# A chunked delta-rule block: state, correction and U as moving operands, block-diagonal operands placed by DMA

## What was changed

`sblk`, `ub` and the masked copies `kblk`, `kqm`, `kjb` are no longer written by VectorE. The state (two PSUM banks, 32 columns per unit), R and U become the moving operands; K and Q (`kqb`), T (`tblk`), the transposed P (`pblk`), the transposed K (`kjb`) and the Gram operand (`gk`) are stationary, placed on the diagonal of zeroed buffers by DMA from SyncE. `kqb`, `tblk`, `kjb`, `pblk` have one buffer each, `gk` two. The state is split once per half chunk with a parity mask; V comes transposed with its bias added on TensorE; the output is transposed back by VectorE. KS and QS, which were one product, become two. The order on every engine is rearranged.

```diff
+        def sp_gram_blocks(sp, a, k, r):
+            if r == 0:
+                sp.wait_ge(kn_split, a + 1)
+            if r >= 2:
+                sp.wait_ge(*ra.on_filled(f"G{r - 2}{KT - 1}", a))
+            for q in range(Q4):
+                for hh in range(HH):
+                    hp = slice(q * C + hh * E, q * C + (hh + 1) * E)
+                    sp.dma_start(gk[hp, r % 2, hh, :, :, q, :]...).then_inc(gk_loaded[r % 2], 16)
+        def sp_kq_blocks(sp, c, k, r):
+            sp.wait_ge(u_filled, c * G4 + r)
+            for q, hp in quads():
+                sp.dma_start(kqb[hp, :, :, :, q, :]..., kq[hp, k, r, ...]...).then_inc(kqb_loaded, 16)
+        def sp_t_blocks(sp, c, r):
...
+            sp.wait_ge(u_filled, c * G4 + r)
+            for q, hp in quads():
+                sp.dma_start(tblk[hp, :, :, q, :]..., tt[hp, :, r, :, :]...).then_inc(tblk_loaded, 16)
+        def sp_pk_blocks(sp, c, k, r):
+            sp.wait_ge(kj_ready, c * G4 + r + 1)
+            sp.wait_ge(so_done, c * G4 + r)
+            for q, hp in quads():
+                sp.dma_start(kjb[hp, :, :, q, :]..., kj[hp, r % 2, :, :, :]...).then_inc(kjb_loaded, 16)
+            sp.wait_ge(p_ready, c * G4 + r + 1)
+            for q, hp in quads():
+                sp.dma_start(pblk[hp, :, :, q, :]..., pt[hp, k, r, :, :, :]...).then_inc(pblk_loaded, 16)
+        def sp_chunk(sp, c, k, t=True, a=True, o=True, load=True):
+            sp_kq_blocks(sp, c, k, 0)
+            sp_pk_blocks(sp, c, k, 0)
...
+            if a:
+                sp_gram_blocks(sp, c + 1, 1 - k, 0)
+                sp_gram_blocks(sp, c + 1, 1 - k, 1)
...
+            sp_t_blocks(sp, c, 0)
+            for r in range(1, G4):
+                sp_kq_blocks(sp, c, k, r)
+                sp_t_blocks(sp, c, r)
+                sp_pk_blocks(sp, c, k, r)
+        def pe_ks(pe, c, r):
+            pe.wait_ge(kqb_loaded, (c * G4 + r + 1) * 16 * Q4)
...
+            for u in range(ku):                       # 8 units
+                ins = mm3(xbank[r % 2][:, u * C:(u + 1) * C], kqb[:, 0, z, u], sp16[:, z, r, u], ...)
         def pe_u(pe, c, r):
+            pe.wait_ge(tblk_loaded, (c * G4 + r + 1) * 16 * Q4)
...
+            for u in range(ku):
+                ins = mm3(xbank[r % 2][:, s:s + C], kqb[:, 1, z, u], sp16[:, z, r, u], ...)
             ins.then_inc(u_filled, 1)
+        def pe_s_and_o(pe, c, r):
+            pe.wait_ge(kjb_loaded, (c * G4 + r + 1) * 16 * Q4)
...
+            pe.wait_ge(pblk_loaded, (c * G4 + r + 1) * 16 * Q4)
...
-            for z in range(2):                        # dve_key_blocks: kqm, kblk
-                for hh in range(HH):
-                    V.tensor_scalar(kqm[...], src, par_col[:, hh:hh + 1], None, ALU.mult)
-            for q in range(Q4):
-                ins = V.tensor_scalar(kblk[...], src, quad_col[:, q:q + 1], None, ALU.mult)
-            for z in range(2):                        # dve_s_blocks
-                ins = V.tensor_tensor(sblk[...], src..., head_mask..., ALU.mult)
         def dve_kj(dve, c, k, r):
-            for q in range(Q4):
-                V.tensor_scalar(kjb_diag[...], kj[...], quad_col[:, q:q + 1], None, ALU.mult)
+            V.transpose(kj[:, r % 2, ...], kq[:, k, r, 0, ...]).then_inc(kj_ready, 1)
         def dve_u(dve, c, r):
-            for q in range(Q4):
-                ins = V.tensor_scalar(ub_diag[...], src, quad_col[:, q:q + 1], None, ALU.mult)
+        def dve_o_turn(dve, c, r):
+            V.transpose(ot[:, r % 2, :, :]..., xbank[r % 2][:, ku * C:2 * ku * C]).then_inc(o_turned, 1)
         def dve_chunk(dve, c, k, t=True, a=True, d=True, o=True):
...
             dve_t_turn(dve, c)
             if a:
                 dve_lanes(dve, n)
+            dve_t(dve, c)
+            dve_kj(dve, c, k, 1)
+            dve_u(dve, c, 0)
+            dve_o_turn(dve, c, 0)
             dve_r(dve, c, k, 1)
             dve_r_low(dve, c, 1)
```

More of the change, by code:

```diff
@@ L163, in gated_delta_block @@
         tt = regI[:, 2 * part:3 * part].bitcast(F16).rearrange("p (r z l i) -> p z r l i", r=G4, z=2, i=C)
-        tblk = [sb("tblk0", [P, 2, UN, Q4, C], F16)[:, :, :, :, :],
-                regI[:, 3 * part:4 * part].bitcast(F16).rearrange("p (z u q i) -> p z u q i", z=2, q=Q4, i=C)]
+        tblk = sb("tblk", [P, 2, UN, Q4, C], F16)
+        pblk = regI[:, 3 * part:4 * part].bitcast(F16).rearrange("p (z u q i) -> p z u q i", z=2, q=Q4, i=C)
+        kqb = sb("kqb", [P, 2, 2, ku, Q4, C], F16)
+        kj = sb("kj", [P, 2, 2, ku, C], F16)
+        kjb = sb("kjb", [P, 2, ku, Q4, C], F16)
         bl = sb("bl", [P, LQ, C])
@@ L168, in gated_delta_block @@
         prod = sb("prod", [P, LQ * (C // 2) ** 2])
[L170 to L188, removed]
+        sp16 = sb("sp16", [P, 2, G4, ku, HH, E], F16)
+        rj = sb("rj", [P, ku, C])
+        rr16 = sb("rr16", [P, 2, 2, ku, C], F16)
+        uc = sb("uc", [P, 2, 2, ku, C], F16)
+        ot = sb("ot", [P, 2, ku, C])
         of = sb("of", [P, 2, G4, KT, P], F16)
@@ L278, in last_lanes, with quads @@
             return capped(c + 2, CHUNKS)
-        def sp_t_blocks(sp, c):
-            for r in range(G4):
+        def quads():
+            return [(q, slice(q * C, (q + 1) * C)) for q in range(Q4)]
+        def sp_gram_blocks(sp, a, k, r):
[6 more added lines that the diff above has]
+                    hp = slice(q * C + hh * E, q * C + (hh + 1) * E)
+                    sp.dma_start(gk[hp, r % 2, hh, :, :, q, :].rearrange("p z u t -> p (z u) t"),
+                                 kq[hp, k, r, 0, :, :, :].rearrange("p z g (b t) -> p (z g b) t", t=C)
+                                 ).then_inc(gk_loaded[r % 2], 16)
@@ L282, in sp_t_blocks @@
+        def sp_kq_blocks(sp, c, k, r):
+            sp.wait_ge(u_filled, c * G4 + r)
+            for q, hp in quads():
+                sp.dma_start(kqb[hp, :, :, :, q, :].rearrange("p w z u t -> p (w z u) t"),
+                             kq[hp, k, r, :, :, :, :].rearrange("p w z g (b t) -> p (w z g b) t", t=C)
+                             ).then_inc(kqb_loaded, 16)
+        def sp_t_blocks(sp, c, r):
+            if r % RH == 0:
                 sp.wait_ge(tl_split, c * LQ + r // RH + 1)
                 sp.sem_inc(sp_passed, 1)
-                sp.wait_ge(u_filled, floor0(c * G4 + r - 1))
@@ L304, in sp_store, with sp_stored @@
                 sp.dma_start(tokens(out, d, b), xd[b * C:(b + 1) * C, k, :, :]).then_inc(out_stored, 16)
+        def sp_stored(sp, d):
             sp.wait_ge(out_stored, d * (16 * BG) + 16 * BG)
             sp.sem_inc(xd_free, 1)
+        def sp_chunk(sp, c, k, t=True, a=True, o=True, load=True):
+            sp_kq_blocks(sp, c, k, 0)
+            sp_pk_blocks(sp, c, k, 0)
+            if t:
+                sp_load_a(sp, c + 2)
+            if a:
+                sp_gram_blocks(sp, c + 1, 1 - k, 0)
+                sp_gram_blocks(sp, c + 1, 1 - k, 1)
+            if o:
+                sp_store(sp, c - 2, k)
+            if a:
+                sp_gram_blocks(sp, c + 1, 1 - k, 2)
+            if o:
+                sp_stored(sp, c - 2)
+            if load:
+                sp_load_d(sp, c, k)
+            if a:
+                sp_gram_blocks(sp, c + 1, 1 - k, 3)
+            sp_t_blocks(sp, c, 0)
[3 more added lines that the diff above has]
+                sp_pk_blocks(sp, c, k, r)
         def pe_turn(pe, a):
@@ L329, in pe_project @@
                 pe.wait_ge(*ra.on_free(n, a))
+                if w == "v":
+                    for z in range(2):
+                        nc.tensor.matmul(ra.bank(n)[:, :], bias_rows[:, z, 2, g * P:(g + 1) * P], ones_row[:, :],
+                                         start=z == 0, stop=False)
                 for t in range(KT):
                     ins = mm3(ra.bank(n)[:, :], lambda z: wqkv[:, z, wi, t, g * P:(g + 1) * P],
-                              lambda z: hf[:, z, t, :], t == 0, t == KT - 1)
+                              lambda z: hf[:, z, t, :], t == 0 and w != "v", t == KT - 1)
                 ins.then_inc(ra.filled(n), 1)
@@ L370, in pe_gram @@
                 for b in range(BG):
[L371 to L374, removed]
-                ins.then_inc(ra.filled(n), 1)
[L377 to L388, removed]
+                    for hh in range(HH):
+                        s = (b * HH + hh) * 2 * C
+                        ins = mm3(ra.bank(n)[:, s:s + 2 * C],
+                                  lambda z: gk[:, r % 2, hh, z, g * BG + b, :, :].rearrange("p q t -> p (q t)"),
+                                  lambda z: kq[:, k, r, :, z, g, b * C:(b + 1) * C], True)
+                ins.then_inc(ra.filled(n), 1)
+        def pe_ks(pe, c, r):
+            pe.wait_ge(kqb_loaded, (c * G4 + r + 1) * 16 * Q4)
+            pe.wait_ge(s_ready, c * 2 + r // 2 + 1)
+            pe.wait_ge(o_turned, floor0(c * G4 + r - 1))
+            for u in range(ku):
+                ins = mm3(xbank[r % 2][:, u * C:(u + 1) * C],
```

(222 more changed lines are left out.)

241 lines of the change are left out of this document (97 added, 144 removed).

## The program it belongs to

```python
q, k, v = x @ wq + bq, x @ wk + bk, x @ wv + bv      # 16 heads of 16
k = k / (norm(k) + 1e-6); beta = sigmoid(x @ wbeta + bbeta)
def _step(Sm, inputs):                               # Sm: 16 x 16 per head and sequence
    q_t, k_t, v_t, beta_t = inputs
    Sk = einsum('bhde,bhe->bhd', Sm, k_t)
    Sm = Sm + beta_t[..., None] * einsum('bhd,bhe->bhde', v_t - Sk, k_t)
    return Sm, einsum('bhde,bhe->bhd', Sm, q_t)
```

## Baseline

| what | value |
|---|---|
| median of 3 runs | 2112.35 us |
| the profiled execution's own time, and its span | 2112.32 us, 2110.6 us |
| busy: TensorE / its weight loads / VectorE | 1346.3 / 1013.7 / 1683.7 us (64% / 48% / 80%) |
| busy: ScalarE / GpSimd | 740.6 / 1180.0 us (35% / 56%) |
| mean granted TensorE clock | 0.767 |
| chain that ended last | VectorE 33%, GpSimd 28%, issue 18%, TensorE 14% |
| DMA queue q1 | 299428 packets, 45.54 MB, 12.0% of 16 engines |
| `tblk<-regI` DMAs (64 KB each) | 128 on each of two buffers, 2.4 us from issue to landing |
| L962 and L967 (R turned, R low), mean of one | 446 and 1444 ns |
| `dve_t_turn` in the chain, two successive chunks | starts at 1017.98 and 1143.47 us |
| GpSimd's inverse in the chain, one chunk | 900.53 to 967.73 us |

### Its profile

One profiled execution on the slowest core, in us unless ns is written; L12 is line 12 of the kernel. 1 busy time (PEld: TensorE's weight loads), 2 busy tenths in 40 slices (PEclk: granted clock), 3 DMA queues, 4 the chain that ended last, 5 costly groups with the idle time before them and its releaser, 6 DMA issues.

```text
span 2110.6 us, 45115 instructions
## 1 busy us (share of the span) xinstructions
PE 1346.3 (64%) x17829; PEld 1013.7 (48%) x17829; DVE 1683.7 (80%) x2938; ACT 740.6 (35%) x1580; POOL 1180.0 (56%) x1211
## 2 busy tenths in 40 slices
PE   4423758576675846757575675757578574776586
PEld 2323545454554545545454554445455454545474
DVE  5698787889888888788888888788887888888552
ACT  3321513325252342515234261433525234251323
POOL 2669384572927558183764928367392755829300
PEclk8655768779696877868777796867868787787788
DMA  4001010201111020111101111020111102001020
GB/s 108 11 0 21 11 22 13 38 3 31 22 33 21 9 38 7 31 21 31 22 2 39 13 31 21 26 27 2 33 19 32 21 11 36 7 21 22 22 31 11
DMA packets 299654, 48.60 MB, mean 23 GB/s; under 512 B 272162, under 2 KB 299172, under 8 KB 299428
## 3 DMA queue, kind: packets, MB, share of 16 engines
q1 hardware_dynamic: 299428, 45.54, 12.0%
HBM read 20.34 MB, written 8.39 MB: 14 GB/s over the span
## 4 chain that ended last, share of the span: by engine, by line
DVE 33%; POOL 28%; issue 18%; PE 14%; ACT 4%; SPq 1%; DMA 1%; DVEq 0%; POOLq 0%; ACTq 0%
POOL regI L1208 12%; PE ps L272 12%; POOL prod L1204 12%; DVE ub L990 4%; DVE kjb L978 4%; DVE sblk L923 3%; DVE kblk L896 3%; DVE kk L942 3%; DVE kqm L890 3%; DVE regI L936 2%; POOL regI L1189 2%; DVE ptmp L906 1%; DVE kj L974 1%; DVE rr L967 1%; DMA tblk<-regI 1%
## 5 line engine op out<-in xcount | busy, mean ns | idle before, releaser
L1208 POOL TENSOR_TENSOR regI<-regI,prod 128x62 f32<-128x62 f32 (+15 forms) x496 | 461.9, 931 | 38.9
L1204 POOL TENSOR_TENSOR prod<-regI 128x62 f32<-128x62 f32 (+15 forms) x496 | 434.5, 876 | 38.9
L1163 POOL TENSOR_TENSOR pt<-ptmp,pt 128x512 f16<-128x512 f32 x60 | 77.3, 1288 | 468.1 <-ACT pt L646 468.1
L272 PE MATMUL ps<-w,gg 128*128 128x256 f16 x1536 | 275.5, 356 | 0.0
L272 PE MATMUL ps<-hd,w 128*128 128x256 f16 x1536 | 240.7, 325 | 5.0 <-DVE xd L1041 2.7
L990 DVE TENSOR_SCALAR ub<-uc,quad_col 128x512 f16<-128x512 f16 x256 | 222.1, 927 | 6.9
L272 PEld LDWEIGHTS ps<-w,gg 128*128 128x128 f16 x1536 | 184.4, 125 | 77.3 <-issue 21.7
L272 PEld LDWEIGHTS ps<-hd,w 128*128 128x128 f16 x1536 | 173.1, 117 | 51.0 <-DVE xd L1041 5.2
L978 DVE TENSOR_SCALAR kjb<-kj,quad_col 128x512 f16<-128x512 f16 x256 | 189.9, 802 | 2.3
L1170 POOL TENSOR_TENSOR gg<-ge,gg 128x512 f16<-128x512 f32 x64 | 82.9, 1296 | 194.5 <-ACT gg L717 194.5
L272 PE MATMUL ps<-kqm,kblk 128*128 128x128 f16 x1536 | 112.1, 237 | 121.7 <-DVE ptmp L906 85.4
(11 more groups left out here) (152 smaller groups left out, 2894.1 us busy)
## 6 DMA issues: line engine op xcount, KB each, us to landing
xa<-in_L_attn_x_dram SPq DMA_DIRECT2D x64, 128.0 KB, 2.8
xd<-in_L_attn_x_dram SPq DMA_DIRECT2D x64, 128.0 KB, 2.6
tblk<-regI SPq DMA_DIRECT2D x128, 64.0 KB, 2.4
regI<-regI SPq DMA_DIRECT2D x128, 64.0 KB, 2.4
out_dram<-xd SPq DMA_DIRECT2D x64, 128.0 KB, 2.3
regI<-in_L_attn_w_dram SPq DMA_DIRECT2D x2, 1024.0 KB
regI<-in_L_attn_wk_dram SPq DMA_DIRECT2D x1, 256.0 KB
regI<-in_L_attn_wq_dram SPq DMA_DIRECT2D x1, 256.0 KB
```

Of the source, the lines that this page charges most:

```text
L272: ins = nc.tensor.matmul(out_, lh(a), rh(b), start=first and n == 0, stop=last and n == 2, skip_group_check=skip)
L1163: nc.gpsimd.tensor_tensor(p_part(1, k, r), ptmp[:, :, :, :], p_part(0, k, r), ALU.subtract).then_inc(p_ready, 1)
L1204: g.tensor_tensor(tmp, al[:, j + 1:C, :, j:j + 1].to_broadcast(shape), tl[:, j:j + 1, :, 0:cols].to_broadcast(shape), ALU.mult).then_inc(p ...
L1208: last = g.tensor_tensor(dst, dst, tmp, ALU.subtract)
```

## Forecast, written ahead of the run

The prediction took VectorE to bound the kernel where the change acts, and DMA placing to take over. About 105 to 108 us a chunk, fifteen chunks saving nearly 20 us each (290 us), gave 1830 us, 8 in 10 between 1700 and 1990.

## Timing with the edit

Run time went up by 1.9%.

The kernel after takes 2155.3 us (median of 4 runs) beside 2111.77 us for the kernel before (median of 4): ratio 1.0191, 95% interval 1.016 to 1.0223. It is slower by 1.9%, where 1830 us was forecast. One of its runs took 3813.72 us; it stands outside the comparison and nothing here explains it.

What follows compares the result with a forecast made beforehand.

Steps and rivals of the forecast that it cites:

- The masked copies go, 747 us of VectorE: VectorE, mostly in the scan: removing the masked copies takes 747 of its 1683.7 us, about 47 us a chunk.
- VectorE bounds the kernel, so the scan falls from 68 to about 50 us: Scan of a chunk: 68.05 us falls to about 50, as 11 until the first U, three groups and a tail.
- A group, now about 17 us, takes 12 to 14: Scan: a group should take 12 to 14 us, since kqb and tblk wait for the group before.
- Eleven us until the first U: Start of a chunk's scan: 11 us pass until the first U, part of the scan's about 50 us.
- The projections stay near 55, since 21 us of issue replace 13 of copies: Projections and Gram products: 32 DMAs, 21 us of issue, replace 13 us of VectorE copies; the stage stays near 55.
- GpSimd's inverse needs about 95 us a chunk, just below the new period: GpSimd: the inverse with the exchanges around it needs about 95 us a chunk; new period about 105 to 108.
- The strongest way to the other side: Single-buffered DMAs queue behind SyncE's in-order waits: group 21 us, Gram products 10 more, near 2400 us; slower 0.10.
- The rival that a second queue gains nothing: Gram DMAs: cost is set behind the issuing engines, so a second issuer doesn't help; 2145 us or more; no chance given.

## Looking back

### Why the prediction was wrong

The kernel became slower by 1.9% (2155.3 us beside 2111.77, ratio 1.0191) because the block-diagonal operands that VectorE used to write are now issued one by one by SyncE, 96 DMAs a chunk at 0.61 to 0.67 us each, and the Gram products wait for 32 of them in a row. With the Gram operand placed by 16 DMAs a chunk in place of 32, with as many pieces of 64 bytes, the kernel took 2031.24 us, 124 us less and 4% faster than before. With all block DMAs halved it took 1988.23 us. (Both variants put other values into the operands, so they show the time and are no kernels to use.) With half the pieces in the same number of DMAs the Gram stage stayed at 23.7 us a chunk (24.0 in the change, 15.9 with half the Gram DMAs), although the whole went down by 66 us, so the number of DMAs counts there and not what they move. The second loss is order: in VectorE's new list the low part of the last GELU quarter stands behind a norm step, TensorE needs it ahead of a group's U, and it waited 139.8 us in all; with those two swapped it waited 83.8 us and the kernel took 2091.39 us, 64 us less.

Point by point:

- *The masked copies go, 747 us of VectorE.* Right in size: VectorE fell from 1683.7 to 1047.9 us, with the new transposes added.
- *VectorE bounds the kernel, so the scan falls from 68 to about 50 us.* This step failed, and it is the largest part of the miss. By the same marks in both traces, from T's turn to the first projection, the chunk took 77.4 us before and 75.4 after: 2 us gained where 18 were forecast. A busy VectorE had been read as the length of the stage. From the first U to the projections TensorE stood idle for 17.2 us a chunk before and for 17.2 after (mean of 12 chunks). Before, it waited there for VectorE's `ub` (8.5), the output (4.0) and GELU (1.7); after, for the GELU low part (10.0), for ScalarE's GELU (3.0), kqb (2.1) and P (1.0). And TensorE itself, busy for 39.67 us of the old scan, bounds it too: 50 us with 11 until the first U leave 39, so the forecast left it no wait at all.
- *A group, now about 17 us, takes 12 to 14.* The 17 was the scan divided by four. In one chunk before, the groups' U products stand 8.2, 10.6 and 19.7 us apart, and in one after, 13.0, 16.6 and 21.1; what came back is the stretch behind the last U, 24.2 us before and 10.7 after. Of the three only the first is as forecast. In the second the DMAs of K and P, single-buffered, wait for the group before and hold up the next kqb in SyncE's list; the third has 9.67 us of the GELU wait in it.
- *Eleven us until the first U.* Counted from where the 68 us begin, it was 12.2 in one chunk before and 12.5 in one after (from T's turn 15.9 and 16.4 in the mean). The split of T started at once, but beside GpSimd's first multiply: two subtractions that take 1.21 us each alone took 4.78 us together.
- *The projections stay near 55, since 21 us of issue replace 13 of copies.* This step failed too. From the first projection to T's turn the chunk took 47.5 us before and 53.7 after. The copies ran a group ahead of the Gram products, inside VectorE's other work; the DMAs begin only after the keys are split, and eight issues for loading and storing x stand among them, 28 us in one list.
- *GpSimd's inverse needs about 95 us a chunk, just below the new period.* Too large, and of no effect: from T's turn to the inverse's end it was 72.7 us (mean of 12 chunks), 56 us ahead of the next turn of T.
- *The strongest way to the other side.* It named the mechanism, the DMAs behind SyncE's in-order list, and nearly the 10 us a chunk for the Gram products (their stage grew from 17.1 to 24.0 us, and halving its DMAs took 8 away), but not its size in all, near 2400 us, and it was given one chance in ten.

The rival that a second queue gains nothing is out as well: with half of the Gram DMAs issued by ScalarE the kernel took 2102.37 us, TensorE's wait for them fell from 180.0 to 30.0 us, and some 107 of these 150 us came back as waits for work that ScalarE's issues delayed (the Gram mask, 70.7 us from none, and the row norm, 53.3 from 17.3). The Trainium skill's page "DMA: Bandwidth & Descriptors" (Issuing engines are not separate DMA queues) says that issuing from several engines saves only the sequencer's time, "which is usually small relative to the DMA itself". That it saves this time agrees with the run; that it is small does not hold here, where 0.609 us of issue stands beside 2.1 us to landing and 32 issues follow one another.

Half the DMAs and the swap together gave 1932.76 us, still 103 us above the forecast. GpSimd doesn't bound that run, though its page puts 45% of the chain there: the inverse ended 41 us before the next turn of T (mean of 12 chunks). In the 52.5 us from the first U to the projections TensorE is busy for 40.2 and waits for the GELU low part (5.9), ScalarE's GELU (3.9) and kqb (1.4); which order would take these away was not tried. The stretch from the first projection to the first Gram product, 21.4 us before and 28.7 in the change, is TensorE's own work for the most part: busy for 20.8 and 26.4 us. Its 36 projection matmuls took 8.4 us before at a mean granted clock of 0.98 over the stretch (1.0 is the level of 2.4 GHz, 0.5 that of 1.2) and 10.5 after at 0.85; the bias product of V and the first KS add 2.4. What lowered the clock there stays open.

### What to carry to other kernels

Before work moves from a compute engine to DMA, write down the issuing engine's list: the number of DMAs times their issue time, in the order in which they stand, and what becomes ready last in front of each. A DMA's bytes say little when its issue is 0.6 us and a stage needs 32 in a row; fewer and larger DMAs, or a second queue whose engine has time, come first. And a busy engine's removed work is worth only the waits that others had for it, minus the ones that the new order brings; no stage gets shorter than the busy time of an engine whose work stays.

### What the hardware showed that was not expected

The issue of a DMA hardly depends on its size: a median of 609 ns for 16 KB in 256 pieces, 629 for 32 KB in 512, 670 to 672 for 64 KB in 1024, and 632 ns when ScalarE issues the first of these.

VectorE's subtraction of two SBUF tensors lost far more time beside GpSimd after the reorder. The split of T took 1211 ns at the median and never over 1226 before; after the change (ns min/median/max):

```profile
L1002 DVE TENSOR_TENSOR regI<-kk,regI x32: 1209/1240/4339, 153.4 to 2037.2; 128x1024 f16<-128x1024 f32 x32
```

In one chunk, the timeline shows what stood beside it:

```profile
1038.87 3.74 POOL L1229 TENSOR_TENSOR regI<-regI,bl 128x2048 f32<-128x2048 f32 x1 [0.22 <-DVE regI L986]
...
1040.04 4.78 DVE L1002 TENSOR_TENSOR regI<-kk,regI 128x1024 f16<-128x1024 f32 x2 [1.25 <-ACT regI L725]
```

GpSimd's multiply ends at 1042.61 and the pair of subtractions at 1044.82, 2.2 us later, about what the two need alone. It is so in 15 of 16 chunks, where the first of the pair took 3.65 to 4.34 us; GpSimd, which began first, lost nothing:

```profile
L1229 POOL TENSOR_TENSOR regI<-regI,bl x16: 3737/3742/3748, 79.3 to 1940.0; 128x2048 f32<-128x2048 f32 x16
```

The Trainium skill's page "SBUF — State Buffer" (Who interferes with whom) states that a VectorE instruction with two SBUF inputs contends with a GpSimd instruction that reads SBUF, through shared ports that are locked exclusively; the trace agrees.
